# Edge attributes split and copied on VectorE between the visits, their stores sent by SyncE, and the stores of kept features moved behind the first attribute loads

**Profile.** One profiled execution on the slowest core, in us unless ns is written; L12 is line 12 of the kernel. 1 busy time (PEld: TensorE's weight loads), 2 busy tenths in 40 slices (PEclk: granted clock), 3 DMA queues, 4 the chain that ended last, 5 costly groups with the idle time before them and its releaser, 6 DMA issues.

```text
span 7300.8 us, 186920 instructions
## 1 busy us (share of the span) xinstructions
PE 5674.4 (78%) x34843; PEld 4633.4 (63%) x34844; DVE 4486.5 (61%) x19972; ACT 2134.2 (29%) x6161; POOL 5031.3 (69%) x10349
## 2 busy tenths in 40 slices
PE   5555788778655768888788888886888888888885
PEld 2355555555555547777677777775767767766773
DVE  3466787777433663333333333333999999999997
ACT  3111100000000242222222222222555555555553
POOL 0377777777777357777777777776777777777771
PEclk8655555555555676665766666665898898899889
DMA  7233333223333133333333333333333333333332
GB/s 219 76 57 58 58 58 57 55 56 58 58 58 58 40 118 107 106 107 107 102 102 102 102 102 102 102 102 126 95 94 94 94 94 94 93 94 94 94 90 72
DMA packets 1128092, 649.01 MB, mean 89 GB/s; under 512 B 782033, under 2 KB 1031683, under 8 KB 1127044
## 3 DMA queue, kind: packets, MB, share of 16 engines
q1 hardware_dynamic: 766708, 357.79, 19.6%
q0 software_dynamic: 137728, 233.30, 10.7%
q10 hardware_dynamic: 223584, 57.12, 3.4%
HBM read 360.62 MB, written 311.42 MB: 92 GB/s over the span
## 4 chain that ended last, share of the span: by engine, by line
PE 23%; issue 14%; POOL 11%; DVE 8%; ACT 3%; DMA 2%; POOLq 1%; DVEq 1%; ACTq 0%; SPq 0%
PE banks L1288 10%; PE banks L1290 6%; POOL rows_by_src L780 2%; PE banks L1335 2%; PE banks L1289 2%; DVE h L1873 2%; DMA rows_by_src<-ring 2%; PE banks L1276 1%; DVE h L1878 1%; DVE ring L1884 1%; ACT ring L996 1%; POOL ring L841 1%; POOL ring L825 1%; POOL ring L822 1%; POOL ring L820 1%
## 5 line engine op out<-in xcount | busy, mean ns | idle before, releaser
L780 POOL DMA_INDIRECT rows_by_src<-ring x1760 | 1784.4, 1014 | 563.3 <-issue 494.7
L752 POOL DMA_INDIRECT wide<-msg_table,ring x1664 | 1630.4, 980 | 764.7 <-issue 459.4
L1288 PE MATMUL banks<-wide,ring 128*128 x3520 | 1254.2, 454 | 256.3 <-ACT ring L989 178.6
L1288 PEld LDWEIGHTS banks<-wide,ring 128*128 128x128 f32 x3520 | 827.6, 289 | 337.6 <-issue 334.3
L1290 PE MATMUL banks<-h,ring 128*128 x3520 | 974.3, 374 | 0.0
L1290 PEld LDWEIGHTS banks<-h,ring 128*128 128x128 f32 x3520 | 846.6, 295 | 125.9
L996 ACT COPY ring<-banks 128x416 f32<-128x416 f32 x880 | 402.5, 510 | 1659.9 <-PE banks L1290 1655.1
L1205 PE MATMUL banks<-wide,ring 128*128 x3520 | 819.7, 415 | 66.1 <-DVE ring L1684 64.1
L1205 PEld LDWEIGHTS banks<-wide,ring 128*128 128x128 f32 x3520 | 786.8, 325 | 128.0 <-issue 124.0
L1841 DVE COPY ring<-ring 128x4 f32<-128x4 f32 x440 | 79.6, 181 | 1233.7 <-DMA rows_by_src<-ring 1233.5
L1170 PE MATMUL banks<-ident,ring 128*128 128x128 f32 x1248 | 426.0, 470 | 526.2 <-ACT ring L927 281.1
(11 more groups left out here) (321 smaller groups left out, 10861.8 us busy)
## 6 DMA issues: line engine op xcount, KB each, us to landing
h<-rows_by_src SPq DMA_DIRECT2D x1776, 105.0 KB, 2.0
ring<-attr_turned SPq DMA_DIRECT2D x440, 128.0 KB, 2.3
attr_turned<-ring ACTq DMA_DIRECT2D x416, 96.0 KB
rows_by_src<-ring POOLq DMA_INDIRECT x1760, 2.5
wide<-msg_table,ring POOLq DMA_INDIRECT x1664
msg_table<-ring SPq DMA_DIRECT2D x100, 256.0 KB, 2.0
ring<-attr_by_dst SPq DMA_DIRECT2D x208, 64.0 KB
attr_turned<-ring ACTq DMA_DIRECT2D x208, 64.0 KB
```

What stands on the lines that cost most here:

```text
L752: g.indirect_dma_start(out=A_g[:, b * GV + u, :], out_offset=None, in_=table[:, :], in_offset=bass.IndirectOffsetOnAxis(ap=A_idx[:, s, u:u ...
L780: g.indirect_dma_start(out=rows_d[:, :], out_offset=bass.IndirectOffsetOnAxis(ap=B_pos[:, s, u:u + 1], axis=0), in_=B_row[:, s, u, :], in_ ...
L1288: mm(b[:, 0:H1], B_DT[:, t, u, :], q_tab[:, w, :].rearrange("p a k -> p (a k)"), start=True, stop=False)
```

**Old kernel.**

| | before |
|---|---|
| median of three runs | 7300.73 us |
| profiled execution, its own time | 7302.53 us |
| span of the profile | 7300.8 us |
| busy: PE / DVE / ACT / POOL | 78% / 61% / 29% / 69% |
| gathers (L752, POOL), x1664 | 980 ns each, from 231.7 to 2432.2 us |
| attribute part copies (L927, ACT), x624 | median 267 ns |
| attribute transposes (L1170, PE), x1248 | median 421 ns |
| subtracting products (L1172, PE), x624 | median 314 ns |
| one-hot of 512 bf16 per partition (L1830, DVE) | 693 ns |
| load of `attr_turned` (L641, SyncE), issue to landing | median 2.3 us, longest 15.4 us |

**Task.**

```python
# layer 0
Ht = jnp.einsum('tmh,nh->tnm', A, h)
msg = Ht[edge_type, edge_src]
m_agg = jax.ops.segment_sum(msg, edge_dst, num_segments=N)
# gates r, z, n from m_agg and h, as below
return (1.0 - z) * n + z * h
# layer 1
feat = jnp.concatenate([x[src], edge_weights, x[dst]], axis=1)   # edge_weights: 212500 x 16
h = jax.nn.relu(feat @ W_att1.T + b_att1)
scores = (h @ W_att2.T + b_att2)[:, 0]
m = jax.ops.segment_max(scores, src, num_segments=num_nodes)
e = jnp.exp(scores - m[src])
alpha = e / jax.ops.segment_sum(e, src, num_segments=num_nodes)[src]
msg = jax.ops.segment_sum(alpha[:, None] * lin_x[dst], src, num_segments=num_nodes)
...
new_h = (1.0 - z) * n + z * msg
```

**Change tried.** VectorE splits the loaded attributes into three bf16 parts before they are transposed: two casts and two subtractions, one step behind each group of visits. TensorE transposes the six bf16 pieces in one go a loop later, into one bank, and VectorE copies all six out in one copy. SyncE issues the stores, and ScalarE is left with the index copies. SyncE's two stores of kept features come after the first four loops of attribute loads instead of before them, and the loads of `src_part` are made in seven pieces instead of eight there.

```diff
+        A_part = part(ring, PARTS * P, 5100).bitcast(bf16).rearrange("p (a j n) -> p a j n", a=PARTS, j=2)
+        A_rest = part(ring, 2 * P, 5100).rearrange("p (j n) -> p j n", j=2)
...
+            at_dst = attrT_d.rearrange("(b q c) p -> b q c p", q=P, c=len(PAIRS))
+
+            def store_blocks(k):
+
+                sp.wait_ge(at_cp, k + 1)
+                for j in range(2):
+                    for n in range(PARTS):
+                        c = [m for m, pair in enumerate(PAIRS) if pair[0] == n]
+                        sp.dma_start(at_dst[ds(k * 2 + j, 1), :, c[0]:c[-1] + 1, :].rearrange("b q c p -> (b q) c p"),
+                                     A_atT[:, j, n, :].unsqueeze(1).to_broadcast([P, len(c), P])).then_inc(at_st[j * PARTS + n], 16)
+
+            def load_blocks(i, k=None):
                 for j in range(2):
                     if not first(i):
-                        sp.wait_ge(at_T, i * 2 * PARTS)
+                        sp.wait_ge(at_sub, 2 * i - 1)
                     sp.dma_start(A_at[:, j, :].rearrange("p (t k) -> p t k", k=ATTR),
                                  at_src[ds(i * 2 + j, 1)].rearrange("a p t k -> (a p) t k")).then_inc(at_in[j], 16)
-            loop(sp, AT_LOOPS, load_blocks)
+                if k is not None:
+                    store_blocks(k)
+            load_blocks(0)
+            load_blocks(1)
+            load_blocks(2, 0)
+            with sp.Fori(3, AT_LOOPS) as i:
+                load_blocks(i, i - 2)
+            store_blocks(AT_LOOPS - 2)
+            store_blocks(AT_LOOPS - 1)
...
-            sp.wait_ge(g_x, NW // 2)
-            sp.dma_start(xs_d[:, :], wide[:, 0:NW * HID]).then_inc(kept, 16)
-            sp.wait_ge(s_h, 2 + N_GROUPS)
-            sp.dma_start(h_d[:, :], h[:, :, :].rearrange("p w k -> p (w k)")).then_inc(kept, 16)
...
             for k in range(EARLY):
                 loop(sp, 4 * (k + 1), load_attrT, 4 * k)
                 if k == 0:
+                    for b in range(2):
+                        sp.wait_ge(t_keep[b], 16 * (T_PAIRS + G_LOOPS))
+                    sp.wait_ge(g_x, NW // 2)
+                    sp.dma_start(xs_d[:, :], wide[:, 0:NW * HID]).then_inc(kept, 16)
+                    sp.wait_ge(s_h, 2 + N_GROUPS)
+                    sp.dma_start(h_d[:, :], h[:, :, :].rearrange("p w k -> p (w k)")).then_inc(kept, 16)
+                if k == 1:
                     sp.wait_ge(kept, 32)
                     for s in range(2):
                         sp.wait_ge(p_st[s], 16 * G_LOOPS)
-                c = slice(k * NW * HID // EARLY, (k + 1) * NW * HID // EARLY)
-                sp.dma_start(wide[:, c], p_d[:, c]).then_inc(p_back, 16)
+                if k:
+                    c = slice((k - 1) * NW * HID // (EARLY - 1), k * NW * HID // (EARLY - 1))
+                    sp.dma_start(wide[:, c], p_d[:, c]).then_inc(p_back, 16)
             loop(sp, LOOPS, load_attrT, 4 * EARLY)
...
-            def pick(i, k=None):
+            def pick(i):
 
                 for s in range(NS):
-                    if i is not None:
-                        if not first(i):
-                            act.wait_ge(a_g[s], 16 * GV * i)
-                        turn(act, "act")
-                        a.copy(A_idx[:, s, :], idx_all[:, ds(i * BODY + s * GV, GV)]).then_inc(a_idx, 1)
-                    if k is not None and s < PARTS:
-                        for j in range(2):
-                            act.wait_ge(at_T, k * 2 * PARTS + 2 * s + j + 1)
-                            if not first(k):
-                                act.wait_ge(at_st[j * PARTS + s], 16 * k)
-                            a.copy(A_atT[:, j, s, :], bank[6 + j][:, 0:P]).then_inc(at_cp, 1)
-                        c = [n for n, pair in enumerate(PAIRS) if pair[0] == s]
-                        for j in range(2):
-                            act.wait_ge(at_cp, k * 2 * PARTS + 2 * s + j + 1)
-                            act.dma_start(at_dst[ds(k * 2 + j, 1), :, c[0]:c[-1] + 1, :].rearrange("b q c p -> (b q) c p"),
-                                          A_atT[:, j, s, :].unsqueeze(1).to_broadcast([P, len(c), P])).then_inc(at_st[j * PARTS + s], 16)
-            pick(0)
-            pick(1, 0)
-            with act.Fori(2, AT_LOOPS) as i:
-                pick(i, i - 1)
-            pick(None, AT_LOOPS - 1)
+                    if not first(i):
+                        act.wait_ge(a_g[s], 16 * GV * i)
+                    turn(act, "act")
+                    a.copy(A_idx[:, s, :], idx_all[:, ds(i * BODY + s * GV, GV)]).then_inc(a_idx, 1)
+            loop(act, AT_LOOPS, pick)
...
-            def turn_blocks(i, a):
-
+            def turn_blocks(k):
+
+                pe.wait_ge(at_sub, 2 * k + 2)
+                if not first(k):
+                    pe.wait_ge(at_cp, k)
                 for j in range(2):
-                    if a == 0:
-                        pe.wait_ge(at_in[j], 16 * (i + 1))
-                    if not (first(i) and a == 0):
-                        pe.wait_ge(at_cp, i * 2 * PARTS + 2 * (a - 1) + j + 1)
-                    last = mm(bank[6 + j][:, 0:P], A_at[:, j, :], ident[:, :], start=True, stop=a == 0)
-                    for b in range(a):
-                        last = mm(bank[6 + j][:, 0:P], minus_b[:, :], A_atT[:, j, b, :], start=False, stop=b == a - 1)
-                    last.then_inc(at_T, 1)
+                    for n in range(PARTS):
+                        m = (j * PARTS + n) * P
+                        last = tr(bank_b[6][:, m:m + P], A_part[:, n, j, :], ident_b[:, :])
+                last.then_inc(at_T, 1)
...
-                    if blocks and s < PARTS:
-                        turn_blocks(i, s)
+                    if blocks and s == 1 and not first(i):
+                        turn_blocks(i - 1)
...
-            pe.wait_ge(p_back, 16 * (EARLY + 1))
+            pe.wait_ge(p_back, 16 * EARLY)
...
-            v.tensor_scalar(minus_b[:, :], ident[:, :], -1.0, None, ALU.mult).then_inc(s_constb, 1)
...
-            def sums0(i, counts=False, ranks=False):
-
-                ch.body(i, 1 + (NS if counts else 0) + (1 if ranks else 0))
+            def split(k, step):
+
+                if step == 0:
+                    if not first(k):
+                        dve.wait_ge(at_T, k)
+                    for at in at_in:
+                        dve.wait_ge(at, 16 * (k + 1))
+                    ch.do(v.tensor_copy(A_part[:, 0, :, :], A_at))
+                if step == 1:
+                    ch.need(ch.base + ch.i * ch.per + ch.k)
+                    v.tensor_tensor(A_rest, A_at, A_part[:, 0, :, :], ALU.subtract).then_inc(at_sub, 1)
+                if step == 2:
+                    dve.wait_ge(at_sub, 2 * k + 1)
+                    ch.do(v.tensor_copy(A_part[:, 1, :, :], A_rest))
+                if step == 3:
+                    v.tensor_tensor(A_part[:, 2, :, :], A_rest, A_part[:, 1, :, :], ALU.subtract).then_inc(at_sub, 1)
+
+            def keep_turned(k):
+
+                dve.wait_ge(at_T, k + 1)
+                if not first(k):
+                    for stored in at_st:
+                        dve.wait_ge(stored, 16 * k)
+                v.tensor_copy(A_atT.rearrange("p j a n -> p (j a n)"), bank_b[6][:, 0:2 * PARTS * P]).then_inc(at_cp, 1)
+
+            def sums0(i, counts=False, ranks=False, blocks=True, ends=True):
+
+                ch.body(i, 1 + (NS if counts else 0) + (1 if ranks else 0) + (2 if blocks else 0))
                 ch.link(v.tensor_copy(A_kl, kl_all[:, ds(i * BODY, BODY)]))
                 if ranks:
                     ch.link(v.tensor_copy(A_w, of_loop(swin_T, i)))
@@ -1694,23 +1724,40 @@
                         add0(i, s - 1)
                     elif not first(i):
                         add0(i - 1, NS - 1)
+                    if s == 0 and ends and not first(i):
+                        split(i - 1, 3)
+                    if s == NS - 1 and ends and not first(i):
+                        keep_turned(i - 1)
+                    if s and blocks:
+                        split(i, s - 1)
...
+            R = COUNT_LOOPS + RANK_LOOPS
+            with dve.Fori(COUNT_LOOPS, R) as i:
+                ch.base -= 4 * COUNT_LOOPS
                 sums0(i, ranks=True)
-            ch.base += 2 * (COUNT_LOOPS + RANK_LOOPS)
-            with dve.Fori(COUNT_LOOPS + RANK_LOOPS, LOOPS) as i:
-                ch.base -= COUNT_LOOPS + RANK_LOOPS
+            ch.base += 4 * R
+            with dve.Fori(R, TILE_LOOPS) as i:
+                ch.base -= 3 * R
                 sums0(i)
+            ch.base += 3 * TILE_LOOPS
+            ch.base -= TILE_LOOPS
+            sums0(TILE_LOOPS, blocks=False)
+            ch.end_loop(TILE_LOOPS + 1)
+            with dve.Fori(TILE_LOOPS + 1, LOOPS) as i:
+                ch.base -= TILE_LOOPS + 1
+                sums0(i, blocks=False, ends=False)
             ch.end_loop(LOOPS)
```

(70 more changed lines are left out.)

**Outcome.** About level: a run takes 0.37% less time than it did.

The changed kernel takes 7273.17 us (median of 8 runs, 7268.87 to 7276.44) where the kernel before took 7299.79 us in the same comparison (8 runs): a ratio of 0.9963, with a 95% interval of 0.9952 to 0.9974. It is 26.6 us faster. The forecast was 7282 us, with a range of 7258 to 7310.

What follows compares the result with a forecast made beforehand. The prediction took GpSimd's own issue of gathers to set the pace while messages are gathered. Its sum was 7300.7 - 18 (start) - 13 (first row load) + 7 (stores) + 5 (dearer gathers) = 7282 us, range 7258 to 7310.

Steps and rivals of the forecast that it cites:

- 18 us won at the start: Start of the gather stage: index copies on VectorE let ScalarE run ahead, winning about 18 us of GpSimd's gap and waits.
- 13 us at the first load of the rows: Behind the node update: the first attribute load no longer stands behind two stores, 15.36 us against a 2.3 us median.
- 7 and 5 us given back: Losses: 7 us from stores falling among the row loads and scatters, some 5 us from a slightly dearer gather.
- GpSimd's pace: Steady gathering: GpSimd's own issue limits, one gather per 1.30 us, so relieving TensorE and ScalarE buys nothing there.
- eight gathers issued before TensorE begins: Start of the gathers: GpSimd may issue two more groups of four ahead of TensorE's sums, winning 10 us of its gap.
- GpSimd's short waits for index copies: While gathering: GpSimd's 20 other waits for ScalarE's index copies add 12.6 us, most of it to be won.
- A dearer gather: While gathering: each gather becomes slightly dearer, costing some 5 us in all.
- VectorE's lag in the ranking: Ranking stretch: VectorE, 78% busy, lags, but gathers may be 11 groups ahead by then and the later stretch catches up.
- A loop's new work of 2.3 us: VectorE's added work per loop of 16 visits, estimated at about 2.3 us from 693 ns for 512 elements.
- The rival forecast: Counting and ranking: VectorE becomes the limit, lagging about 1 us per loop over 77 loops; about 7335 us, slower 0.15.

**Why the prediction was right in its time and wrong in its main cause.**

The time came out within the range, 9 us below the forecast. The sum behind it (18 us won at the start, 13 us at the first load of the rows, 7 and 5 us given back) had the right sign in every term, but the largest term was missing and others were mis-sized. That the total came so near was luck: the 24.2 us that the forecast did not have were partly taken back by gathers that became 14.8 us dearer than forecast and by 6.3 us in a last stage that the change leaves alone.

**Main cause, missed.** The kernel is faster mainly because TensorE's sums are no longer tied to the gathers loop by loop. There are 110 loops of visits and 104 loops of gathers. Before, TensorE's attribute products in visit loop i waited for ScalarE's copies, which stood behind ScalarE's wait for the gathers of loop i, so with the last gather some six loops of visits were left: 47.4 us from its start to the start of the last product. After the change it is 23.2 us, a gain of 24.2 us out of 26.6 us. With those waits alone put back into the changed kernel the tail was 53.1 us, with the last gather no later than in the changed kernel (2421.8 us for 2425.9 us), and the kernel took 7286.01 us where the kernel before took 7275.00 us; a kernel with the whole change but for a hold of the first gathers, which costs it some 8 us, took 7265.31 us beside them and had a tail of 23.1 us. The forecast took GpSimd's pace for the whole limit of the stage and concluded that taking work off TensorE and ScalarE buys nothing in its steady part. The gathers did not come faster there, it is true; but the order of waits sets how far TensorE is behind when the gathers stop, and the forecast did not ask what is left at that moment.

**The start of the stage, right in its mechanism.** The forecast gave 10 us to eight gathers issued before TensorE begins, and up to 12.6 us to GpSimd's short waits for index copies. GpSimd's gap fell from 47.9 to 37.1 us, and of 21 waits for ScalarE one is left. With the gathers held to 20 until TensorE began, the rest of the change in place, they took 8.2 us more from first to last (2204.1 us for 2195.9 us). Over the whole stage, and not its start alone, GpSimd's idle time among the gathers fell by 24.4 us (764.7 - 193.7 to 737.1 - 190.5), where the forecast had 18 us. 22.1 us of that are waits for ScalarE (22.4 to 0.3 us), more than the 12.6 us counted in the forecast; the rest of the idle time, the shorter gap with it, fell by only 2.3 us.

**A dearer gather, mis-sized.** Forecast 5 us; measured 19.8 us, as the busy time of the gathers rose from 1630.4 to 1650.2 us. That eats nearly all of the gain at the start: the last gather starts only 6.3 us earlier. VectorE's new work does it. With both casts cut to 8 elements the gathers took 20.4 us less from first to last, with both subtractions cut 10.3 us less. The forecast drew the price from two stretches with VectorE at 78% and 41%, as a matter of its busy share.

The traces show another path. The median gather stayed at 947 ns, and those of over 1000 ns became more: 245 for 182 of 1,664. Of the 245, 241 overlapped VectorE's one-hot of the visits or its comparison for the ranking, two operations that the kernel had before (175 of the 182 there). The 162 gathers that overlapped a cast and neither of those two took 946 to 947 ns in the mean, and none was over 1000 ns. So a cast does not lengthen the gather beside it. What the new work changes is where the one-hots and comparisons fall within a gather: comparisons that began 200 to 400 ns into one were 46 before the change and 88 after it, and every one of those gathers took over 1000 ns. With the casts cut they were 53, with a mean gather of 981 ns, and with the subtractions cut 83, with 987 ns. Of the 47 that began 600 to 700 ns into one in the changed kernel, none did. This is read from the traces; no run moved these operations alone, and the share of the subtractions themselves is not separated.

**VectorE's lag in the ranking, right.** Forecast: it lags and nothing is lost. The last ranking product (its start) moved from 1880.5 to 1891.9 us, 11.4 us later, and the gathers ran on. With the subtractions cut it came at 1848.6 us, so VectorE's new work does set when the ranking ends. A loop's new work of 2.3 us was close: the two casts, two subtractions and the copy measured 1.97 us by their medians (294, 284, 419, 419 and 558 ns), and 2.22 us where the first cast took 540 ns. The rival forecast, that this lag outgrows the lead and costs 35 us, did not come about.

**The stores of kept features, half right.** The gain at the first load was forecast as 13 us and is 13.6 us. What the stores give back inside the row stage was forecast as 7 us; with the stores put back in front the stage was 10.6 us shorter (2327.1 us for 2337.7 us), and 11.8 to 14.1 us shorter than in the three kernels timed beside it. So this part of the change is worth 0 to 3 us and not 6 us.

**Left open.** The stage behind the last scatter took 6.3 us longer in the profiled execution (2251.8 us for 2245.5 us), though nothing in it was changed. In the other kernels' traces, which share that stage, it was 2232.2 to 2251.5 us. The granted clock does not put them in order: 2232.2 us went with 0.86 and the 2245.5 us with 0.89. No run here isolates it. The changed kernel was also not timed on the chip where its parts were taken apart, so what each part is worth rests on intervals of single traces.

**What to carry to other kernels.**

When two loops of different length run side by side (110 and 104 here), look for an engine whose instruction order ties them. A copy that stands behind a wait for the other loop makes a third engine follow that loop round by round; this costs nothing in the steady part and is paid at the end as a tail, 24.2 us here. Count what is left when the bounding engine stops, here by the products per 20 us around that moment. And work moved to VectorE next to GpSimd's indirect DMAs cannot be priced by VectorE's free time: here it cost them 19.8 us. Look in the trace at which VectorE operations overlap the DMAs that became longer; they need not be the ones that were added.

**What the runs showed of the hardware that was not expected.**

The same cast of 128x256 f32 to bf16 took a median of 294 ns from 300 to 780 us and 540 ns in the counting and ranking stretch from 850 to 1850 us. These are its instruction views in the changed kernel, for those two stretches:

```profile
L1688 DVE CAST ring<-ring x24: 286/294/328, 305.6 to 776.1; 128x256 bf16<-128x256 f32 x24
...
L1688 DVE CAST ring<-ring x48: 293/540/547, 863.8 to 1843.3; 128x256 bf16<-128x256 f32 x48
```

Cut to 8 elements, it still rose from 172 to 416 ns:

```profile
L1691 DVE CAST ring<-ring x24: 165/172/174, 304.3 to 772.4; 128x8 bf16<-128x8 f32 x24
...
L1691 DVE CAST ring<-ring x49: 409/416/424, 860.1 to 1849.1; 128x8 bf16<-128x8 f32 x49
```

The extra 244 to 246 ns does not depend on the size, and it is not the stretch that brings it: with the subtractions cut, the same cast took 294 ns there.

```profile
L1691 DVE CAST ring<-ring x50: 293/294/295, 855.2 to 1842.1; 128x256 bf16<-128x256 f32 x50
```

What brings it is the gather beside the cast. In the changed kernel 34 of the 104 first casts were long (over 346 ns). All 34 began 514 to 527 ns into a gather, and all ended 1059 to 1062 ns after the start of that gather, 112 to 118 ns after its end, whenever they had begun. None of those that began up to 513 ns into a gather, or more than 800 ns into one, was long. So the long casts wait for the gather to end, and VectorE pays for the meeting, not GpSimd.

The median gather hardly moved in any of these kernels (944 or 947 ns); the dearer mean comes from single gathers that are longer, 245 of over 1000 ns where there were 182, about 1250 ns each.

And the kernel before took 7275.00 us on one chip and 7299.45 to 7299.79 us in the other two comparisons, nearly as far apart as the change is worth, so only times of one comparison can be set against each other.
